# Query and key parts laid out for the stacks on the way out, stacks cleared in two steps, tokens loaded by batch

## The diff under test

Six things are changed; the arithmetic of every output stays.

1. A tile's parts are written to DRAM by six transfers, one for each part of the stack, in the layout of the stack (head, part, channel). They are read back by one transfer for each lane and chunk: two per tile in all three attentions. Before it was one write and 12 reads per tile (8-channel heads) or one write and 6 reads (32-channel heads).
2. The stacks' clearing is divided by place: VectorE clears place 0 of `k` and `q` first, place 1 after its work on the first projections. Before, VectorE cleared both places of `k` and GpSimd both places of `q`.
3. GpSimd's other clearings (`max_parts`, `v`) come after its splitting of the first tiles.
4. The rows of -1 of place 1 are loaded after the first stack is on its way.
5. The load stage fetches the tokens batch by batch, runs unrolled with two sets of norm tiles, and VectorE takes the statistics of batch b before it applies the norm of batch b-1.
6. The two routers are loaded once, in the load stage; the four expert stages no longer load them.

```diff
 def stage_load(core, ahead):
...
         def _(sp):
-            sp.dma_start(core.ident[:, :], d["ident"]).then_inc(const_loaded, 16)
...
-            sp.dma_start(core.x[:, :, :], x_tokens).then_inc(loaded, 16)
+            for b in range(B):
+                sp.dma_start(core.x[:, b * TB:(b + 1) * TB, :], d["x"][b].rearrange("(j p) c -> p j c", p=P)).then_inc(loaded[b], 16)
+                if b == 0:
+                    for dst, name in consts:
+                        sp.dma_start(dst[:, :], d[name]).then_inc(const_loaded, 16)
             ahead.load(sp, ahead_loaded)
...
         @block.vector
         def _(dve):
-            dve.wait_ge(loaded, 16)
-            with dve.Fori(0, B) as b:
+            def apply(b):
+                dve.wait_ge(rstd_ready, b + 1)
+                if b >= 2:
+                    dve.wait_ge(turned, b - 1)
+                norm_apply(nc, core, b, places[b % 2]).then_inc(xn_ready, 1)
+
+            for b in range(B):
+                dve.wait_ge(loaded[b], 16)
                 chain.at(b * NORM_STEPS)
-                norm_stats(nc, dve, core, chain, b).then_inc(var_ready, 1)
-                dve.wait_ge(rstd_ready, b + 1)
-
-                dve.wait_ge(turned, b + 1)
-                norm_apply(nc, core, b).then_inc(xn_ready, 1)
+                norm_stats(nc, dve, core, chain, b, places[b % 2]).then_inc(var_ready, 1)
+                if b > 0:
+                    apply(b - 1)
+            apply(B - 1)
...
 def stage_attention(core, cfg, w, held, stack_rows, token_rows=None):
...
-    READS = len(copies("q")) * cfg.halves + len(copies("k"))
+    WRITES = 16 * len(Q_PARTS)
+    READS = cfg.lanes * cfg.chunks * len(cfg.tiles)
...
             sp.wait_ge(stacks_cleared, 2)
-            for dst, src in minus_loads:
+            for dst, src in minus_loads[:cfg.lanes]:
                 sp.dma_start(dst, src).then_inc(minus_loaded, 16)
...
                     rows = KW if what == "k" else P
-                    sp.dma_start(w["scratch"][place, t, :, 0:rows].rearrange("s p t -> p s t"), parts[0:rows, t])\
-                      .then_inc(parts_written[t], 16)
+                    out = stack_rows[place, t, 0:rows * len(Q_PARTS)].rearrange("(h s d) t -> s h d t", s=len(Q_PARTS), d=D)
+                    for number, part in enumerate(K_PARTS if what == "k" else Q_PARTS):
+                        sp.dma_start(out[number], parts[0:rows, t, part]).then_inc(parts_written[t], 16)
...
-                    sp.wait_ge(parts_written[t], b * 16 + 16)
+                    sp.wait_ge(parts_written[t], b * WRITES + WRITES)
                     stacks, heads = (k, KT) if what == "k" else (q, QT // cfg.halves)
-                    for stack_rows, c, part, lane in copies(what):
-                        src = w["scratch"][place, t, part, 0:rows].rearrange("(h e d) t -> e d h t", e=cfg.lanes, d=D)[lane]
-                        sp.dma_start(stacks[stack_rows, place, c, at * heads:(at + 1) * heads], src)\
-                          .then_inc(stacks_ready[place], 16)
+                    back = stack_rows[place, t, 0:rows * len(Q_PARTS)].rearrange("(h e m) t -> e m h t", e=cfg.lanes, m=len(Q_PARTS) * D)
+                    for lane in range(cfg.lanes):
+                        for c, numbers in enumerate(cfg.chunk_parts):
+                            first, size = lane * cfg.lane, len(numbers) * D
+                            sp.dma_start(stacks[first:first + size, place, c, at * heads:(at + 1) * heads],
+                                         back[lane][numbers[0] * D:numbers[0] * D + size]).then_inc(stacks_ready[place], 16)
...
             stack(0, 0)
             refill(0, 0)
+            sp.wait_ge(stacks_cleared, 4)
+            for dst, src in minus_loads[cfg.lanes:]:
+                sp.dma_start(dst, src).then_inc(minus_loaded, 16)
             stack(1, 1)
...
         def _(pool):
             for tile, value in clears[:WEIGHTS_CLEARED]:
                 nc.gpsimd.memset(tile, value).then_inc(cleared, 1)
-            nc.gpsimd.memset(q[:, :, CH - 1], 0.0).then_inc(stacks_cleared, 1)
-            for tile, value in clears[WEIGHTS_CLEARED:]:
-                nc.gpsimd.memset(tile, value).then_inc(cleared, 1)
...
             for n, item in enumerate(PREP):
                 tile += bank_item(-1, n, 0, item, 0, tile)
+            for tile, value in clears[WEIGHTS_CLEARED:]:
+                nc.gpsimd.memset(tile, value).then_inc(cleared, 1)
...
-            nc.vector.memset(k[:, :, CH - 1], 0.0).then_inc(stacks_cleared, 1)
+
+            for tile in (k, q):
+                nc.vector.memset(tile[:, 0, CH - 1], 0.0).then_inc(stacks_cleared, 1)
...
+            dve.wait_ge(parts_ready, TILES)
+            for tile in (k, q):
+                nc.vector.memset(tile[:, 1, CH - 1], 0.0).then_inc(stacks_cleared, 1)
...
 def stage_linear(core, w, experts, ahead=None):
...
-            sp.dma_start(router[:, :], w["router"]).then_inc(S["router_loaded"], 16)
...
-            pe.wait_ge(S["router_loaded"], 16)
```

More of the change, by code:

```diff
@@ L49, in __init__ @@
         self.minus_half = self.sbuf(ctx, "minus_half", [P, TB])
+        self.routers = {n: self.sbuf(ctx, f"router_{n}", [P, dram[n + "_router"].shape[1]]) for n in "fh"}
         self.stats = self.sbuf(ctx, "stats", [P, TB, 6])
@@ L103, in settle, with __init__, norm_stats @@
         engine.wait_ge(self.sem, self.base + self.n)
-def norm_stats(nc, dve, core, chain, b):
+class NormPlace:
+    def __init__(self, core, ctx, name):
+        self.stats = core.sbuf(ctx, name + "_stats", [P, TB, 6])
+        self.mean_var = core.sbuf(ctx, name + "_mean_var", [P, TB, 2])
+        self.var_eps = core.sbuf(ctx, name + "_var_eps", [P, TB])
+        self.rstd = core.sbuf(ctx, name + "_rstd", [P, TB])
+        self.xn = core.sbuf(ctx, name + "_xn", [P, TB, C])
+def norm_stats(nc, dve, core, chain, b, place=None):
+    place = place or core
     nc.vector.memset(core.pause[:, :], 0.0)
     for j in range(TB):
-        last = nc.vector.bn_stats(core.stats[:, j, :], core.x[:, ds(b * TB + j, 1), :].rearrange("p a c -> p (a c)"))
+        last = nc.vector.bn_stats(place.stats[:, j, :], core.x[:, ds(b * TB + j, 1), :].rearrange("p a c -> p (a c)"))
     chain.inc(last)
@@ L118, in norm_stats, with norm_rstd, norm_apply, norm_turn @@
     for j in range(TB):
-        last = nc.vector.bn_aggr(core.mean_var[:, j, :], core.stats[:, j, :])
+        last = nc.vector.bn_aggr(place.mean_var[:, j, :], place.stats[:, j, :])
     chain.inc(last)
     chain.settle(dve)
[L122 to L130, removed]
+    return nc.vector.tensor_scalar(place.var_eps[:, :], place.mean_var[:, :, 1], EPS, None, ALU.add)
+def norm_rstd(nc, core, place=None):
+    place = place or core
+    return nc.gpsimd.tensor_tensor(place.rstd[:, :], place.var_eps[:, :], core.minus_half[:, :], ALU.pow)
+def norm_apply(nc, core, b, place=None):
+    place = place or core
     for j in range(TB):
-        last = nc.vector.tensor_scalar(core.xn[:, j, :], core.x[:, ds(b * TB + j, 1), :].rearrange("p a c -> p (a c)"),
-                                       core.mean_var[:, j, 0:1], core.rstd[:, j:j + 1], ALU.subtract, ALU.mult)
-    return last
-def norm_turn(nc, core, out):
+        last = nc.vector.tensor_scalar(place.xn[:, j, :], core.x[:, ds(b * TB + j, 1), :].rearrange("p a c -> p (a c)"),
+                                       place.mean_var[:, j, 0:1], place.rstd[:, j:j + 1], ALU.subtract, ALU.mult)
+    return last
+def norm_turn(nc, core, out, place=None):
+    place = place or core
     for j in range(TB):
-        last = nc.tensor.transpose(out[:, j * P:(j + 1) * P], core.xn[:, j, :], core.ident[:, :])
+        last = nc.tensor.transpose(out[:, j * P:(j + 1) * P], place.xn[:, j, :], core.ident[:, :])
     return last
@@ L148, in stage_load @@
     nc, d = core.nc, core.dram
-    loaded, const_loaded, ahead_loaded = core.sem("x_loaded"), core.sem("const_loaded"), core.sem("ahead_loaded")
-    made = core.sem("constants_made")
+    const_loaded, made, ahead_loaded = core.sem("const_loaded"), core.sem("constants_made"), core.sem("ahead_loaded")
+    loaded = [core.sem(f"x_loaded_{b}") for b in range(B)]
     chain = Count(core.sem("load_chain"))
@@ L153, in stage_load @@
     turned, taken = core.sem("turned"), core.sem("taken")
-    x_tokens = d["x"].rearrange("b (j p) c -> p (b j) c", p=P)
+    consts = [(core.ident, "ident"), (core.ident16, "ident16"), (core.mask_ij, "mask_ij"), (core.mask_ji, "mask_ji")]
+    consts += [(core.routers[n], n + "_router") for n in "fh"]
     with ExitStack() as ctx:
         bank = core.psum(ctx, "turn_bank", [P, 2, T])
+        places = [NormPlace(core, ctx, f"norm_{u}") for u in range(2)]
         block = ctx.enter_context(nc.Block())
@@ L160, in _ @@
         def _(sp):
-            sp.dma_start(core.ident[:, :], d["ident"]).then_inc(const_loaded, 16)
-            sp.dma_start(core.ident16[:, :], d["ident16"]).then_inc(const_loaded, 16)
```

(52 more changed lines are left out.)

## The program it belongs to

```python
x = x + L0_attn_a(layernorm(x))   # 16 heads of 8 channels, rope on q and k, causal, biases
x = x + L0_ffn(layernorm(x))      # linear experts, top 2 of 8
x = x + L0_attn_b(layernorm(x))   # complex attention with decays, 16 heads
x = x + L0_ffn(layernorm(x))
x = x + L1_attn_a(layernorm(x))   # 8 query heads of 32 channels, 2 key heads, partial rope, gated
x = x + L1_ffn(layernorm(x))      # gated experts, top 2 of 9
x = x + L1_attn_b(layernorm(x))   # 16 heads of 8 channels, q from a small matrix per head, no rope
x = x + L1_ffn(layernorm(x))

# one attention (scores, softmax, values, output)
att = softmax(mask(einsum('bhqd,bhkd->bhqk', q, k) / sqrt(d)))
y = einsum('bhqk,bhkd->bhqd', att, v)
return y.transpose(0, 2, 1, 3).reshape(B, T, C) @ wp + bp
```

## The kernel as it stood

| | before |
|---|---|
| median of 3 runs | 4118.87 us (4110.35 to 4133.62) |
| profiled execution | 4106.42 us, span 4104.5 us |
| TensorE (PE) busy | 3368.1 us, 82% |
| VectorE (DVE) busy | 2959.0 us, 72% |
| ScalarE (ACT) busy | 2488.5 us, 61% |
| GpSimd (POOL) busy | 1895.6 us, 46% |
| mean granted TensorE clock | 0.934 |
| transfers | 142768 packets, 170.77 MB |

### Profiler output for the unedited kernel

One profiled execution on the slowest core, in us unless ns is written; L12 is line 12 of the kernel. 1 busy time (PEld: TensorE's weight loads), 2 busy tenths in 40 slices (PEclk: granted clock), 3 DMA queues, 4 the chain that ended last, 5 costly groups with the idle time before them and its releaser, 6 DMA issues. The chain is left out here.

```text
span 4104.5 us, 70481 instructions
## 1 busy us (share of the span) xinstructions
PE 3368.1 (82%) x22255; PEld 2076.0 (51%) x22298; DVE 2959.0 (72%) x5482; ACT 2488.5 (61%) x4874; POOL 1895.6 (46%) x1783
## 2 busy tenths in 40 slices
PE   2888875899999999999999668999959648778596
PEld 1444464566666666666666653433347512222374
DVE  3777746899898989999999565667643458888433
ACT  1444434799999999999999432333324426666343
POOL 3222114677777777776766243333217531010175
PEclk9999987999999999999999788999969869999698
DMA  2222111011111111111111211212111222221113
GB/s 60 50 51 43 36 55 36 21 28 26 24 25 25 24 26 24 27 23 24 25 24 23 63 36 44 63 47 55 34 59 53 77 52 49 41 55 29 56 52 98
DMA packets 142768, 170.77 MB, mean 42 GB/s; under 512 B 21254, under 2 KB 104392, under 8 KB 142412
## 3 DMA queue, kind: packets, MB, share of 16 engines
q1 hardware_dynamic: 130908, 143.30, 14.5%
q0 software_dynamic: 9216, 18.89, 1.6%
q10 hardware_dynamic: 2304, 4.20, 0.3%
HBM read 86.89 MB, written 36.18 MB: 30 GB/s over the span
## 5 line engine op out<-in xcount | busy, mean ns | idle before, releaser
L831 ACT ACTIVATE probs<-score_bank 128x1024 f32<-128x1024 f32 (+1 forms) x576 | 563.6, 978 | 732.6 <-PE score_bank L697 730.4
L1015 DVE TENSOR_REDUCE maxima<-max_bank 128x2 f32<-128x1024 f32 (+2 forms) x576 | 668.2, 1163 | 323.3 <-PE max_bank L657 322.6
L2354 POOL TENSOR_TENSOR g<-knorm,e_tab 128x512 f32<-128x512 f32 (+3 forms) x512 | 447.7, 907 | 368.7 <-ACT knorm L2192 356.8
L712 PE MATMUL out_bank<-probs,v 128*32 128x256 f32 (+2 forms) x4352 | 416.4, 398 | 0.9 <-ACT probs L831 0.5
L1892 PE MATMUL proj_bank<-xT,pack 128*128 128x512 f32 x768 | 387.1, 613 | 21.4 <-issue 11.4
L697 PE MATMUL score_bank<-q,k 64*128 64x512 bf16 (+2 forms) x1504 | 297.7, 361 | 92.2 <-ACT probs L831 58.5
L657 PE MATMUL max_bank<-k,q 62*128 62x512 bf16 (+3 forms) x1525 | 309.1, 366 | 50.1 <-DMA q<-v_scratch 30.2
L1938 PE MATMUL y_bank<-v,pT 128*128 128x128 f32 x2560 | 319.6, 282 | 29.2 <-ACT scaled L2223 29.2
L1938 PEld LDWEIGHTS y_bank<-v,pT 128*128 128x128 f32 x2560 | 308.2, 198 | 31.8 <-issue 31.8
L1912 PE MATMUL s_bank<-k,q 128*128 128x512 f32 (+3 forms) x1024 | 299.2, 435 | 5.7 <-POOL q L2336 4.2
L2207 ACT ACTIVATE u<-u,neg_max 128x512 f32<-128x512 f32 (+3 forms) x512 | 281.5, 551 | 1.5
(11 more groups left out here) (298 smaller groups left out, 8118.3 us busy)
## 6 DMA issues: line engine op xcount, KB each, us to landing
swapped<-crossed SPq DMA_DIRECT2D x256, 128.0 KB, 2.3
q<-g_scratch SPq DMA_DIRECT2D x96, 128.0 KB, 3.0
xcur<-xT SPq DMA_DIRECT2D x37, 256.0 KB, 2.3
y_all<-expert_rows SPq DMA_DIRECT2D x32, 256.0 KB, 5.8
a_scratch<-parts SPq DMA_DIRECT2D x16, 384.0 KB, 2.4
k<-a_scratch SPq DMA_DIRECT2D x96, 64.0 KB
q<-a_scratch SPq DMA_DIRECT2D x96, 64.0 KB
g_scratch<-parts SPq DMA_DIRECT2D x16, 384.0 KB, 2.5
```

What stands on the lines that cost most here:

```text
L712: last = nc.tensor.matmul(out_bank[ST * r:ST * (r + 1), g % OP, low:high], v[:, place, j, cfg.khead(g * HG + r), :], probs[:, where, r % 2 ...
L831: nc.scalar.activation(probs[:, (g * NS + o) % SLOTS, :, 0:width], score_bank[:, o % SP_, :, 0:width], ACT.Exp, scale=cfg.scale).then_inc( ...
L1015: nc.vector.tensor_reduce(out, found, AX_X, ALU.max).then_inc(max_free, 1)
L2354: last = nc.gpsimd.tensor_tensor(part(g[:, m % 2], i), knorm[:, 0:WIDTH[i]], part(e_tab[:, parity(m)], i), ALU.mult)
```

## On the chip

New time over old: 1.0184, so slower.

The changed kernel takes 4190.57 us, the median of 4 runs (4189.52 to 4212.12); beside them the kernel before took 4114.61 us (4 runs, 4110.18 to 4133.62). The ratio is 1.0184, with a 95% interval of 1.0147 to 1.0221. The profiled execution has a span of 4187.7 us at a mean granted clock of 0.918 (before: 4104.5 us at 0.934). The granted clock is TensorE's, as a share of its full speed.

What follows compares the result with a forecast made beforehand. The prediction took stage starts, where all engines hang on one chain, as what the change shortens: 16 + 11 + 16 + 3 + 5 = 51 us, 48 after overlap losses, giving 4071 us, 8 times in 10 between 4050 and 4095.

Steps and rivals of the forecast that it cites:

- Nothing here acts on the steady part of a stage: All stages: the change acts only where a stage starts and all engines hang on one chain; 51 us of gains there.
- The grouped one gains 3 us from the clearing: Grouped attention's start: it already reads 32 partitions at a time, so only the changed clearing helps, by 3 us.
- The way to the other side: Six writes per tile and doubled bytes make 21 later batches 5 us late: 105 us lost, 4176 us; slower: chance 0.03.
- The load stage, 16 us: Load stage: VectorE starts near 4.5 us, not 13.25, and a batch takes 2.6 us, not 3.66; about 16 us gained.
- The attention starts, 11 and 16 us: First and bilinear attention starts: earlier clearing and faster reads of q together gain about 11 and 16 us.
- the travel of the parts by way of DRAM: First and bilinear attention starts: two wide reads run nearly twice as fast, winning 9 us each after five more writes.
- The routers, 5 us in four starts: Four starts where PE waits for routers: the transfer is about 2 us each, of which 5 us in all count.
- The sum: Whole program: 16 + 11 + 16 + 3 + 5 = 51 us, all on the path; 48 us after some loss in overlaps.

## Afterwards

### Why the prediction was wrong

**The main cause.** The change writes the parts of q and k to DRAM in the order head, part, channel. A write of one part then consists of as many separate blocks as the tile has heads, and the traces show about so many of the 16 DMA engines at work on it. In the grouped attention that is 2 for k and 4 for q: the mean DMA share was 0.14 and 0.26 while they were written (2.2 and 4.2 engines), and the k reads could start 10.6 us after the first write's issue instead of 2.8. The stacks of each batch came too late, TensorE waited 8.5 to 15.3 us at each of the seven later batches and 32.7 us at the first (before: 10.4), and this one stage grew from 579.9 to 679.7 us, more than the 76 us that the program lost between the medians. With the same six writes laid out as dense blocks of 64 or 128 rows, and six narrow reads, the DMA share was 0.40 and 0.70, the stage took 580.0 us and the program 4109.43 us (0.9954 of the kernel before beside it). With one unused row after each head in that layout, so that the heads no longer merge, the stage took 693.4 us and the program 4219.08 us (1.0217).

The Trainium skill has this rule, in "DMA: Bandwidth & Descriptors", section "Why a DMA increments its semaphore by 16 and not by 1": a transfer issued from SyncE runs on the largest number of engines, 16 at most, that divides the slowest dimension of both its sides. By that rule the writes get 2 and 4 engines in the grouped stage and 16 in the two others, the old reads of 8 rows get 8, and the wide ones of 48 rows 16. The traces agree: shares of 0.14 and 0.26 (2.2 and 4.2 engines) in the grouped stage; up to 0.80 for the first attention's k writes (12.8 engines); 0.46 for the old reads (7.4) and 0.88 for the wide ones (14.1), each at the first attention's start.

**"Nothing here acts on the steady part of a stage": this step failed.** The prediction had all gains and no loss outside the starts, since it saw no wait of TensorE for these transfers in steady batches. The trace of before does show two such waits, both small, in steady batches of the first attention (us in total, times, longest):

```profile
PE score_bank L686 <- DMA q<-a_scratch: 2.7, 2, 1.8
```

In the grouped attention there was none behind its start. That says only that the transfers of before came in time, not by how much. In one steady batch of the grouped attention, before:

```profile
2783.92 0.43 SPq L554 DMA_DIRECT2D q<-g_scratch  x1
...
2790.57 1.03 PE L697 MATMUL score_bank<-q,k 128*128 128x512 bf16 x4
```

The first of these is the batch's last read of q, the second the first score matmul that needs it. Such a read took 3.0 us from issue to landing in the median, so the slack was about 3.7 us, an estimate. In this batch the chain from k's first write to the last reads of q grew from 24.1 to 37.8 us, by 13.7; less the slack that leaves 10.0, and the wait measured in the same batch of the change is 10.14 us. On average a steady batch grew from 65.6 us to 76.6. Part of that is not the wait itself but the clock after it: four matmuls took 1.88 us right behind that wait, at a granted clock of 0.50, and 1.03 us 6 us later, at 1.00. Over the stage TensorE's busy time rose from 509.3 to 522.4 us for the same 2325 matmuls.

**"The grouped one gains 3 us from the clearing": wrong in sign.** That was the gain expected for the grouped attention's start. The time from the stage's start to the first score matmul went from 34.3 to 53.1 us. The clearing alone gave 1.2 us there, since GpSimd's later clearing of `v` then ended last; the writes on 2 and 4 engines took the rest.

**The way to the other side was named, with the wrong cause and too little weight (slower: 3 in 100).** The prediction had 21 batches, each 5 us late, from six writes and doubled bytes. It was 7 batches and a stage's start in one stage, each batch 10 to 16 us longer, and number and bytes were innocent: with dense blocks they cost nothing that shows in the stage's 580.0 us. The prediction saw that a narrow read fills 8 partitions and takes long, and did not ask the same of the writes: how many rows, in how many blocks.

**The load stage, 16 us: right as a stage, worth little as time.** It went from 45.2 to 27.9 us. But the kernel before with this part alone took 4116.9 us, 0.9998 of before (0.9983 to 1.0013), though its load stage was 18.1 us shorter. In the profiles the time comes back mostly in the first linear stage (126.2 to 135.4 us) and in the decay attention (1634.3 to 1640.9), with equal work; in the linear stage the granted clock was 0.74 instead of 0.81. That it is given back is measured on the whole time; where and how is read from one profile of each, and what makes the clock fall more often there is open.

**The attention starts, 11 and 16 us: right in kind, too high in size.** They measured 7.4 us (45.4 to 38.0) and 12.4 (42.4 to 30.0). Of that the clearing alone gave 4.6 and 7.1, against the 2.4 and 7 expected. The term that was sized wrongly is the travel of the parts by way of DRAM, expected to win 9 us in each: what the clearing leaves is 2.8 and 5.3, and against the changed kernel with the old transfers in all three attentions (44.5 and 32.4 us to the first score matmul) it is 6.4 and 2.4. The reads of q, from issue to first matmul, fell from 11.4 to 7.4 us, where almost a halving was expected; before them the six writes take 3.8 us to issue where one took 0.4.

**The routers, 5 us in four starts: too high.** The first linear stage was 3.5 us shorter, but this stage varies by more than that with the clock; the two gated ones changed by -0.7 and +0.4 us. The share of the routers alone was not tried.

**The sum** of 51 us took the gains at the starts at full length. With dense writes in the grouped stage (4109.43 us), all the rest of the change is worth 0.46% (0.25 to 0.66), about 19 us, where 48 were expected. With the parts written in one transfer and read back in 12 or 6 narrow ones, as before, in all three attentions (4129.23 us), it was worth nothing that can be told from the noise (1.0006, 0.9982 to 1.0031). So the new travel, with wide reads in the stages with 16 heads and dense writes in the grouped one, is of use. On the kernel before of the first comparison (4114.61 us) the ratio 0.9954 would be 4096 us: at the upper edge of the predicted 4050 to 4095, and far from its middle.

### What to carry to other kernels

Before a transfer's layout is changed, write down the outermost dimension of both sides in each configuration that runs the code: a rearrangement that is harmless with 16 heads left 2 and 4 of 16 engines at work with fewer. A DMA share over the stretch of one transfer (0.14 x 16 is 2.2 engines) shows it at once. On this chip one unused row between the heads, with the same bytes, made the stage 113 us longer. That no engine waits for a transfer says nothing about how much later it may come; measure the slack, from its landing to its first use (here about 3.7 us), before the chain is made longer.

### What the runs showed that was not expected

- A TensorE wait of 10 us costs more than its length: the eight matmuls behind it took 1.88 and 1.91 us per four, in place of 1.03, at a granted clock of 0.50.
- A linear expert stage with equal work (672 matmuls; VectorE 80.3 us busy each time) took 119.5 us at a granted clock of 0.86 and 135.7 at 0.74 in profiles of kernels that differ only elsewhere or in the load of the router. Such a swing is as large as the gain of 17 us that the load stage made, and a gain of this size at the start of a program must be measured in the whole time. The Trainium skill, "TensorE: Matmul & The Clock Gate", section "Part 1: The HAM clock gate", says that the gate's state follows how busy the engine has been, from a window that does not start with the kernel, so that equal kernels can differ; the clocks of 0.74 to 0.86 on equal work agree with that, and two profiles of the kernel before itself had 0.85 and 0.81 in the first linear stage, but no run here isolates it.
- In the middle of the transfers wide reads had a DMA share of 0.88 at 143 GB/s, narrow ones of 8 rows 0.46 at 78. Rate and share rose alike, 1.8 and 1.9 times, so the gain looks like more engines at work; no run separates it from the smaller number of transfers.
